# DLRM tower: written-out loops, a third one-hot buffer, and direct placement of the second set of looked-up features

**Profile.** How to read it: one execution, slowest core, us unless ns; L and a number is a source line. 1 busy time by engine, 2 the same in 40 slices (tenths; PEclk the granted TensorE clock), 3 DMA queues, 4 the chain that set the end, 5 groups by cost and what they waited for, 6 DMA issues and landing times.

```text
span 417.6 us, 12681 instructions
## 1 busy us (share of the span) xinstructions
PE 329.5 (79%) x5364; PEld 258.3 (62%) x5364; DVE 231.2 (55%) x373; ACT 152.3 (36%) x264; POOL 280.2 (67%) x299
## 2 busy tenths in 40 slices
PE   0239777669799978978899978688889978857976
PEld 0126555557577756856687657466677757646875
DVE  1638999708917890379637861639628871230220
ACT  2113413456043615425152525125142516351442
POOL 2777777777777777777777777777777777760010
PEclk9977989859999999989999999869999999975999
DMA  4555754522532253223522262223522232230010
GB/s 129 165 174 164 201 157 116 128 54 63 159 79 69 62 138 105 65 54 91 155 53 72 69 176 57 66 59 89 150 60 65 62 85 53 66 81 17 14 23 5
DMA packets 30728, 38.12 MB, mean 91 GB/s; under 512 B 9194, under 2 KB 23697, under 8 KB 30676
## 3 DMA queue, kind: packets, MB, share of 16 engines
q0 software_dynamic: 9312, 18.94, 17.4%
q1 hardware_dynamic: 19866, 15.80, 14.4%
q10 hardware_dynamic: 1498, 2.58, 1.8%
HBM read 34.20 MB, written 0.01 MB: 82 GB/s over the span
## 4 chain that ended last, share of the span: by engine, by line
PE 54%; DVE 24%; issue 9%; DMA 8%; ACT 4%; SPq 1%; DVEq 0%; ACTq 0%
DVE onehot L466 20%; PE looked_ps L345 14%; PE gram_ps L371 14%; PE mlp_ps L403 12%; DMA ids_wide<-ids_looked 7%; PE mlp_ps L415 6%; PE turned L357 6%; ACT embT L545 3%; DVE embT L217 3%; PE mlp_ps L423 2%; DVE parts L484 1%; SPq L225 1%; ACT staged L538 1%; DMA z<-gram 1%; ACT gram L207 0%
## 5 line engine op out<-in xcount | busy, mean ns | idle before, releaser
L316 POOL DMA_INDIRECT rows<-tbl,ids_now x288 | 276.3, 959 | 95.4 <-issue 81.7
L466 DVE TENSOR_SCALAR onehot<-ids_wide,row_number 128x513 fp32r<-128x513 int32 x256 | 172.6, 738 | 54.7 <-PE looked_ps L345 35.6
L345 PE MATMUL looked_ps<-onehot,parts 125*128 125x512 f32 x512 | 146.4, 433 | 52.4 <-DVE parts L484 31.0
L345 PEld LDWEIGHTS looked_ps<-onehot,parts 125*128 125x128 f32 x512 | 99.8, 205 | 85.8 <-DVE onehot L466 29.4
L217 DVE COPY embT<-turned 128x512 f32<-128x512 f32 (+2 forms) x84 | 48.9, 588 | 108.0 <-PE turned L357 107.9
L207 ACT COPY gram<-gram_ps 27x432 f32<-27x432 f32 x124 | 63.3, 510 | 74.9 <-PE gram_ps L371 73.8
L371 PE MATMUL gram_ps<-embT 128*27 128x27 f32 x4096 | 57.9, 200 | 29.3 <-issue 18.5
L371 PEld LDWEIGHTS gram_ps<-embT 128*27 128x27 f32 x4096 | 48.6, 111 | 44.7 <-issue 39.5
L538 ACT COPY staged<-looked_ps 128x512 f32<-128x512 f32 x32 | 18.5, 586 | 98.0 <-PE looked_ps L345 82.2
L403 PE MATMUL mlp_ps<-z,w 126*128 126x256 f32 (+1 forms) x216 | 49.4, 365 | 1.7 <-DMA z<-gram 1.7
L357 PE MATMUL turned<-identity,rows 128*128 128x128 f32 x288 | 48.5, 283 | 2.6 <-issue 2.0
(11 more groups left out here) (20 smaller groups left out, 44.1 us busy)
## 6 DMA issues: line engine op xcount, KB each, us to landing
ids_wide<-ids_looked SPq DMA_DIRECT2D x32, 256.5 KB, 4.9
rows<-tbl,ids_now POOLq DMA_INDIRECT x288, 4.0
gram<-tbl SPq DMA_DIRECT2D x4, 500.0 KB
bottom<-bottomT SPq DMA_DIRECT2D x8, 128.0 KB
gram<-tbl ACTq DMA_DIRECT2D x2, 500.0 KB
staged<-tbl ACTq DMA_DIRECT2D x2, 500.0 KB
z<-gram SPq DMA_DIRECT2D x7, 78.0 KB
w<-W ACTq DMA_DIRECT2D x1, 512.0 KB
```

Source lines behind the costliest of these rows:

```text
L316: pool.indirect_dma_start(rows[p][:, GATHERED.index(f), :], None, tables[f - 1], bass.IndirectOffsetOnAxis(ap=ids_now[:, slot, f - 1:f], a ...
L345: mm = pe.matmul(looked_ps[n % 2][:], parts[0:VROWS, n, part, HALF_CHUNKS * half + c, :], onehot[half][0:VROWS, c, 0:WIDE], start=(half == ...
L466: ins = dve.tensor_scalar(onehot[half][:, c, :], ids_wide[:, n % SET, :, 0:RUN], row_number[:, k:k + 1], None, ALU.is_equal)
```

**Old kernel.**

| | before |
|---|---|
| timed runs, median (lowest to highest) | 416.54 us (415.06 to 419.09) |
| profiled execution, its own time | 419.39 us |
| profiled execution, span | 417.6 us |
| mean granted TensorE clock | 0.935 of full speed |
| TensorE matmul (PE) busy | 329.5 us, 79% |
| VectorE (DVE) busy | 231.2 us, 55% |
| ScalarE (ACT) busy | 152.3 us, 36% |
| GpSimd (POOL) busy | 280.2 us, 67% |

**Reference program.**

```python
e = jnp.stack([tbl_0[ids[:, 0]], ..., tbl_25[ids[:, 25]]], axis=1)   # (2048, 26, 128)
all_emb = jnp.concatenate([r_bottom_output[:, None, :], e], axis=1)  # (2048, 27, 128)
gram = jnp.einsum('bfd,bgd->bfg', all_emb, all_emb)
z = gram[:, _TRIU_I, _TRIU_J]                                        # 351 pairs
h = jnp.concatenate([z, r_bottom_output], axis=1)                    # 479 columns
h = jnp.maximum(h @ W_top1 + b_top1, 0.0)                            # 512
h = jnp.maximum(h @ W_top2 + b_top2, 0.0)                            # 256
y = h @ W_top3                                                       # 1
```

**Modification.**

- The loops over wide tiles 2 and 3 of the TensorE, VectorE, ScalarE and SyncE programs are written out. GpSimd's loop stays.
- There are three one-hot buffers instead of two. VectorE fills three ahead, for the second set while it handles the second tile of the first set's pair, and for the next wide tile's first set likewise in the pair before it. Before, only the second set had two filled ahead in this way.
- The sets are regrouped. The second set's result goes from PSUM to `embT` for the first pair directly and, for the second pair, through a `staged` tile of half the width. The semaphore `lookup_placed` counts once per set.
- The first identifier load is split in two. ScalarE, after each staging, issues the loads of the wide rows of identifiers that SyncE issued. The last two table loads go through SyncE once earlier tables' places are free, in place of loads into `staged` at the start.

The diff, cut to its core:

```diff
-LOOKED_UP = (8, 12, 17, 19, 20, 22, 24, 26)
+
+
+SETS = ((12, 22, 19, 20), (8, 17, 26, 24))
+LOOKED_UP = SETS[0] + SETS[1]
...
+WIDE_SLOTS = 4
+BUILT = 3
...
-        onehot = [sb(f"onehot{b}", [P, HALF_CHUNKS, WIDE + 1], F32R) for b in range(2)]
+        ids_wide = sb("ids_wide", [P, WIDE_SLOTS, RUNS, RUN + 1], I32)
+        onehot = [sb(f"onehot{b}", [P, HALF_CHUNKS, WIDE + 1], F32R) for b in range(BUILT)]
         parts = sb("parts", [P, NL, PARTS, VCHUNKS, P], F32R)
-        staged = sb("staged", [P, NL, WIDE])
+        staged = [sb("staged0", [P, len(SETS[0]), WIDE]), sb("staged1", [P, len(SETS[1]), PAIR])]
...
+        AHEAD = BUILT
 
         def halves_of(k):
 
-            return [(n, half) for n in range(SET * k, SET * (k + 1)) for half in range(2)]
+            return [(n, half) for n in range(FIRST[k], FIRST[k + 1]) for half in range(2)]
+
+        def built(q, n, half):
+
+            return 2 * (NL * q + n) + half
...
         def first_turns(n):
 
-            p, slot = n // SET, n % SET
-            return [(p, g) for g in range(NG) if 1 + g * (SET - 1) // NG == slot]
+            return [(p, g) for p in range(2) for g in range(NG) if (1, NL - 4)[p] + g // 2 == n]
...
+        def load_wide(engine, q, n):
+            engine.dma_start(ids_wide[:, n % WIDE_SLOTS, :, 0:RUN],
+                             ids_looked[0:1, bass.ds(RUNS * RUN * (NL * q + n), RUNS * RUN)]
+                             .to_broadcast([P, RUNS * RUN]).rearrange("p (r c) -> p r c", r=RUNS)
+                             ).then_inc(wide_loaded[n % WIDE_SLOTS], 16)
...
-            sp.dma_start(ids_now[:], ids[0:SLOTS * P, :].rearrange("(t p) f -> p t f", p=P)
-                         ).then_inc(first_ids_loaded, 16)
-            for n in range(SET):
-                load_wide(0, n, True)
-                load_small(sp, len(FIRST_BY_ACT) + n)
+            sp.dma_start(ids_now[:, 0, :], ids[0:P, :]).then_inc(first_ids_loaded[0], 16)
+            sp.dma_start(ids_now[:, 1:SLOTS, :], ids[P:SLOTS * P, :].rearrange("(t p) f -> p t f", p=P)
+                         ).then_inc(first_ids_loaded[1], 16)
+            for n in range(WIDE_SLOTS):
+                load_wide(sp, 0, n)
+                load_small(sp, SMALL_BY_ACT + n)
+            for n in range(SMALL_BY_ACT + WIDE_SLOTS, SMALL_SLOTS):
+                load_small(sp, n)
...
+            for n in range(SMALL_SLOTS, NL):
+                sp.wait_ge(low_cast, n - SMALL_SLOTS + 1)
+                load_small(sp, n)
...
-            with sp.Fori(2, NWIDE) as q:
+            for q in range(2, NWIDE):
                 for k in range(2):
                     j = 2 * q - 3 + k
                     pack(j, 2 * j + 2, b=k)
-                    for n in range(SET * k, SET * (k + 1)):
-                        load_wide(q, n)
...
-                    pe.wait_ge(looked_staged, NL * q + n - 1)
+
+                    pe.wait_ge(looked_staged, NL * q + n - (1 if n > 0 else 0))
...
-                                       onehot[half][0:VROWS, c, 0:WIDE], start=(half == 0 and c == 0 and part == 0),
+                                       onehot[built(q, n, half) % BUILT][0:VROWS, c, 0:WIDE], start=(half == 0 and c == 0 and part == 0),
...
-            with pe.Fori(2, NWIDE) as q:
+            for q in range(2, NWIDE):
...
-                if not (first and n == 0):
-                    dve.wait_ge(looked_up, 2 * (NL * q + n) + half - 1)
+                dve.wait_ge(wide_loaded[n % WIDE_SLOTS], 16 * (NL // WIDE_SLOTS * q + n // WIDE_SLOTS + 1))
+                h = built(q, n, half)
+                if h >= BUILT:
+                    dve.wait_ge(looked_up, h - BUILT + 1)
                 for c in range(HALF_CHUNKS):
...
-                if k == 0:
+                if (q, k) == (1, 0):
...
-                    if k == 0 and 2 <= g < 2 + AHEAD:
-                        build_onehot(q, *halves_of(1)[g - 2])
+                    if 2 <= g < 2 + AHEAD:
+                        if k == 0:
+                            build_onehot(q, *halves_of(1)[g - 2])
+                        elif k == 1 and q + 1 < NWIDE:
+                            build_onehot(q + 1, *halves_of(0)[g - 2])
...
-            with dve.Fori(2, NWIDE) as q:
+            for q in range(2, NWIDE):
...
-            def stage_lookup(q, n, first=False):
+            def stage_lookup(q, n, first=False, load=None):
+
+                k = SET_OF[n]
                 if not first:
                     act.wait_ge(lookup_placed, 2 * NPLACES * q)
-                elif n >= NL - STAGED_ROWS * (NL - SMALL_SLOTS):
-                    act.wait_ge(low_cast, NL - (NL - 1 - n) // STAGED_ROWS)
                 act.wait_ge(looked_up, 2 * (NL * q + n + 1))
-                act.copy(staged[:, n, :], looked_ps[n % 2][:]).then_inc(looked_staged, 1)
-
+                if k == 0:
+                    act.copy(staged[0][:, n, :], looked_ps[n % 2][:]).then_inc(looked_staged, 1)
+                else:
+                    place = act.copy(embT[:, :, LOOKED_UP[n]], looked_ps[n % 2][:, 0:PAIR])
+                    if n == NL - 1:
+                        place.then_inc(lookup_placed, 1)
+                    act.copy(staged[1][:, n - FIRST[1], :], looked_ps[n % 2][:, PAIR:WIDE]).then_inc(looked_staged, 1)
+                if load is not None:
+                    load_wide(act, load, (n + WIDE_SLOTS) % NL)
 
             def place_lookups(q, b, k):
-                act.wait_ge(looked_staged, NL * q + SET * (k + 1))
+                act.wait_ge(looked_staged, NL * q + FIRST[k + 1])
                 for n, features in PLACES[k]:
                     step = features[1] - features[0] if len(features) > 1 else 1
-                    act.copy(embT[:, :, features[0]:features[-1] + 1:step],
-                             staged[:, n:n + len(features), PAIR * b:PAIR * (b + 1)].rearrange("p n s -> p s n")
-                             ).then_inc(lookup_placed, 1)
+                    at = PAIR * b if k == 0 else 0
+                    place = act.copy(embT[:, :, features[0]:features[-1] + 1:step],
+                                     staged[k][:, n:n + len(features), at:at + PAIR].rearrange("p n s -> p s n"))
+                place.then_inc(lookup_placed, 1)
...
                     place_lookups(q, 0, 0)
-                    for n in range(SET, NL):
-                        stage_lookup(q, n)
-                    place_lookups(q, 0, 1)
+                    for n in range(FIRST[1], NL):
+                        if n + WIDE_SLOTS < NL:
+                            stage_lookup(q, n, load=q)
+                        else:
+                            stage_lookup(q, n, load=q + 1)
                 else:
                     for m in range(2):
                         place_lookups(q - 1 if q is not None else NWIDE - 1, 1, m)
                     if q is not None:
-                        for n in range(SET):
-                            stage_lookup(q, n)
+                        for n in range(FIRST[1]):
+                            stage_lookup(q, n, load=q)
 
             for h in range(HALVES):
                 move_gram(0, 0, h, True)
@@ -619,7 +628,7 @@
             mlp(0, 0, grams_of=1, first=True)
             look_up_phase(2, 1, 1)
             mlp(1, PAIR, grams_of=2)
-            with act.Fori(2, NWIDE) as q:
+            for q in range(2, NWIDE):
```

More of the change, by code:

```diff
@@ L37 @@
 NL = len(LOOKED_UP)
-SET = NL // 2
-assert NL % 4 == 0
+FIRST = [0, len(SETS[0]), NL]
+SET_OF = [0] * len(SETS[0]) + [1] * len(SETS[1])
 PLACES = []
 for k in range(2):
-    n, copies = SET * k, []
-    for run in evenly_spaced(LOOKED_UP[SET * k:SET * (k + 1)], SET):
+    n, copies = 0, []
+    for run in evenly_spaced(SETS[k], NL):
         copies.append((n, run))
@@ L47 @@
     PLACES.append(copies)
-NPLACES = sum(len(copies) for copies in PLACES)
+NPLACES = 2
 QUAD = 32
@@ L55 @@
 SLOTS = 4
+WIDE_SLOTS = 4
+BUILT = 3
+assert NL % WIDE_SLOTS == 0
 RUNS = 3
@@ L92, in tower @@
     SMALL_SLOTS = F * PAIR // (VCHUNKS * P)
-    STAGED_ROWS = VCHUNKS * P // WIDE
-    assert VCHUNKS % 2 == 0 and STAGED_ROWS * WIDE == VCHUNKS * P
-    assert NL - STAGED_ROWS * (NL - SMALL_SLOTS) > 1
+    assert VCHUNKS % 2 == 0
     PACKED = 16 * len(TRIPLES)
@@ L111, in tower @@
         row_number = sb("row_number", [P, VCHUNKS])
-        ids_wide = sb("ids_wide", [P, SET, RUNS, RUN + 1], I32)
-        onehot = [sb(f"onehot{b}", [P, HALF_CHUNKS, WIDE + 1], F32R) for b in range(2)]
+        ids_wide = sb("ids_wide", [P, WIDE_SLOTS, RUNS, RUN + 1], I32)
+        onehot = [sb(f"onehot{b}", [P, HALF_CHUNKS, WIDE + 1], F32R) for b in range(BUILT)]
         parts = sb("parts", [P, NL, PARTS, VCHUNKS, P], F32R)
-        staged = sb("staged", [P, NL, WIDE])
+        staged = [sb("staged0", [P, len(SETS[0]), WIDE]), sb("staged1", [P, len(SETS[1]), PAIR])]
         bottom = [sb(f"bottom{b}", [P, PAIR]) for b in range(2)]
@@ L124, in small @@
         def small(n):
[L126 to L129, removed]
+            return in_gram[:, n % SMALL_SLOTS]
```

(45 more changed lines are left out.)

**Forecast.** TensorE and VectorE set the pace, GpSimd's gathers cap the gain. Steady part 14 + 6 (loop edges) + 3 (placement) - 4 = 19 us, with start-up 3 us 22, cut to about 16: 401 us, range 395 to 410.

**After the run.**

| | before | after |
|---|---|---|
| timed runs, median (lowest to highest) | 417.18 us (415.06 to 419.09) | 395.44 us (395.12 to 397.84) |
| profiled execution, its own time | 419.39 us | 397.84 us |
| profiled execution, span | 417.6 us | 396.0 us |
| mean granted TensorE clock | 0.935 | 0.948 |

What follows compares the result with a forecast made beforehand.

Steps and rivals of the forecast that it cites:

- the gathers cap the gain: GpSimd's 288 gathers, one each 1.25 us, the last landing near 378 us, limit what TensorE can gain before waiting for rows.
- the cap stood at 17 us: Last transpose at 395.1 us, last gather landing near 378: TensorE gains only some 17 us; sum of 22 cut to about 16.
- splitting the first identifier load: At the start, may let GpSimd's gathers begin 1 or 2 us earlier.
- Start-up, 3 us: Two table loads of 0.5 MB leave the front of the queues, estimated at 3 us less waiting.
- The third buffer, 14 us of one-hot waits less: Steady part: building moves to VectorE's idle time in the dense layers; of TensorE's 19.6 us one-hot waits, 5.6 us stay.
- Three builds before the last placement, 4 us put back: VectorE's builds ahead of each pair's last placement delay the first set's grams: 2 us per occurrence, 4 us in all.
- The loop edges, 6 us: TensorE's waits without a visible releaser at the loop edges, 2.8 and 3.7 us, estimated 6 us in all, go.
- The strongest way to the other side, 421 us: Extra builds delay transposes and grams in every pair, written-out code brings fetch stalls: 421 us; slower by over 1% 0.04.

**Why the prediction was right, and where its terms were off.**

The prediction was 401 us, range 395 to 410, faster; 395.44 us came out, at the low edge of the range. Its outline held: TensorE's steady-state waits go, the start-up gets shorter, and GpSimd's gathers cap the gain. Several terms were off, and they partly cancelled.

**The main cause of the measured outcome.** TensorE waits less from three sources, and GpSimd's chain of gathers then decides how much of that counts. With the gathers thinned, so that they don't hold TensorE up, the kernel took 389.6 us, 26.4 us less than the kernel before (416.01 us). Three parts of this were measured. The loads of the start alone, put into the kernel before, saved 7.6 us (408.44 us; ratio 0.979, interval 0.973 to 0.985). The loops written out alone saved about 7 us (ratio 0.983, interval 0.976 to 0.990). The third one-hot buffer was worth 4 to 9 us with the gathers thinned. That makes 19 to 24 of the 26.4 us. The rest, some 3 to 8 us, would be left for filling ahead for the first set, placing the second set straight from PSUM, and the smaller traffic of the thinned gathers; these were not run apart. What the placement took away is in the trace: TensorE's wait for ScalarE's placements went from 7.9 to 0.8 us. With all gathers the kernel takes 395.44 us: the gathers' pace takes 5.8 us back.

**That the gathers cap the gain: right, and shown.** The prediction read 288 gathers, one each 1.25 us, with hardly a wait for TensorE, as a chain that TensorE could catch up with. It did: the last transpose began 21.4 us after the last gather's issue before, and 4.0 us after it now, the time that the rows take to land, and TensorE waits 8.2 us for rows. With two gathers per tile left out the kernel took 389.6 us, 5.8 us less. With the first gather 4.7 us later and all else the same it took 400.17 us, 4.7 us more. The engine that was idle 28.5 us at the end of the kernel before, and had no part in the chain of waits that ended last, has 15% of that chain in the kernel after and with TensorE sets its end. The Trainium skill, "DMA: Bandwidth & Descriptors", section "SWDGE vs HWDGE vs iDMA", says that for DMAs issued from GpSimd a core of that engine computes the descriptors in software; the trace agrees with a cost on the issuing side, as each gather keeps GpSimd busy for 0.94 us and 1.25 us pass from one to the next in every kernel here, while the busy share of the DMA engines ranges from 0.2 to 0.7 between slices.

**That the cap stood at 17 us: the size was off.** The prediction gave splitting the first identifier load 1 or 2 us. The first gather moved from 10.8 to 6.1 us and the last from 373.7 to 367.8 us. With the load in one piece the kernel took 400.17 us, close to the forecast of 401 us. This term alone, 4.7 us, is most of the 5.6 us between forecast and result. That the rest came out so close is partly luck: the sum before the cap was 22 us, and with the gathers thinned the gain was 26.4 us, so the start-up and the loops were sized too low, and the cap kept it from showing.

**Start-up, 3 us: mis-sized.** It alone is worth 7.6 us. The prediction counted two table loads of 0.5 MB less at the front of the queues. It didn't read VectorE's gaps in the start-up, 11.67, 6.43 and 0.84 us behind loads of the wide identifiers. After the change only the first is left, 10.83 us. With only the loads of the start changed, these gaps fell from 18.9 to 13.2 us in sum, and the first dense-layer matmul began 6.8 us earlier. The kernel after begins it 13.4 us earlier (102.7 instead of 116.1 us); what gave the further 6.6 us was not run apart.

**The third buffer, 14 us of one-hot waits less: right as a wait, wrong as time.** TensorE's waits for one-hots fell from 19.6 to 4.6 us; 5.6 us were forecast to stay. But with two buffers all of them are back (21.6 us) and the kernel takes 397.95 us. The 2.5 us between two and three buffers isn't clear of noise. With the gathers thinned the step from three to two buffers is 7 to 9 us (389.6 to 396.65 and 398.42 us), or 4 to 6 us after the 3.1 us by which the kernel before was slower on the chip that ran the two-buffer kernel with fewer gathers. So the cap hides some 2 to 6 us of it. About half of the one-hot waits saved goes into the new wait of the next point: with the gathers thinned, 16.2 us of one-hot waits less came with 7.7 us of waits for placements.

**Three builds before the last placement, 4 us put back: real, and bigger.** Two waits of 2 us were forecast. There are two of 2.9 us and four more of 0.8 to 1.0 us, 9.3 us in all; with two buffers it is 0.5 us. The clock adds to it. In the kernel after TensorE stood for 2.9 us up to 163.7 us, waiting for the last placement, and the granted clock then fell (columns: bounds, length, busy time of PE, PEld, DVE, ACT and POOL with their instructions, granted clock, DMA share, GB/s):

```profile
160.00:164.00 4.00, 1.11 (x39) 0.38 (x37) 3.78 (x9) 0.54 (x2) 3.04 (x4) 1.00 0.20 54
164.00:168.00 4.00, 3.90 (x124) 3.15 (x109) 0.00 (x0) 2.05 (x4) 3.08 (x4) 0.64 0.23 57
```

With two buffers the same phase has no gap above 1.1 us, and full clock:

```profile
164.00:168.00 4.00, 3.60 (x114) 2.17 (x113) 2.73 (x7) 0.84 (x2) 3.06 (x4) 1.00 0.20 55
```

A granted clock of 0.5 is the lower of the engine's two levels, 1.2 GHz against 2.4 GHz; 0.64 is a mix of the two within the stretch. The Trainium skill, "TensorE: Matmul & The Clock Gate", Part 1, says that the array is held at the lower level by default and that activity releases it; the trace agrees in that the granted clock fell behind this gap in the kernel after, and was 0.94 in the next 4 us, in which TensorE was busy for 3.9 us.

**The loop edges, 6 us: right in kind, a little low.** In the kernel before TensorE stood 2.8 and 3.7 us without a releaser, the second time where the loop came round, and the granted clock was 0.57 and 0.50 in the 4 us after them. With only the loops written out the kernel was 7 us shorter (4 to 10 us), the longer gap is gone, the shorter one is 1.8 us, and the wait without a releaser fell from 18.5 to 11.2 us. The Trainium skill, "Runtime: NRT & Kernel Launch", section "Instruction fetch mechanics", says that a taken branch to a target outside the fetched window stops the engine until it has been fetched, and that straight code is fetched ahead; the run agrees in that the gap goes with the branch. It doesn't go to zero: the kernel after still has 14.2 us of such waits, 5.2 us of it in one piece from 71 to 76 us, among the first gram matmuls. Their cause wasn't tried.

**The strongest way to the other side, 421 us.** Its first half, later grams behind the extra builds, took place and cost less than the one-hot waits it replaced. Its second half, stalls of written-out code, didn't: with only the loops written out the waits without a releaser were 11.2 us instead of 18.5 us.

**What to carry to other kernels.**

Look for an engine that hardly waits, even if no chain of waits passes through it: the distance from its last instruction to the instruction that uses it bounds what the rest can gain, and an earlier start of its first instruction moves that bound. Gains add up until that distance is used and then hide one another, so a part that is worth 4 to 9 us can look worth 2.5 us when it is taken out of the finished kernel. Buffers filled ahead cost something too: check what stands behind the extra builds on the filling engine.

**What the runs showed of the hardware.**

An idle stretch of TensorE of two to four microseconds was paid more than once. In the kernel before, after a gap of 3.73 us, the granted clock was 0.50 for the 8 us from 270 to 278 us, and eight lookup matmuls took 3.78 us against 2.14 us at full clock; after a gap of 2.79 us at 177.6 us it was 0.57 for the 4 us from 180 us on. With only the loads of the start changed, a gap of 2.01 us at 170.7 us was followed by 0.61 for the 4 us from 174 us on. With two buffers TensorE had 22 one-hot waits of at most 0.9 us each between 120 and 340 us, and no slice in that stretch shows a granted clock under 0.9. So in these traces many short waits cost what they lasted, and one long one cost more. The written-out loops show it in the sum: the waits without a releaser fell by 7.3 us (18.5 to 11.2 us), three other waits of TensorE grew by 4.4 us together (one-hots 19.6 to 20.9, ScalarE's placements 7.9 to 9.7, table parts 31.0 to 32.3 us), and its busy time, which stretches at the lower clock, fell from 329.5 to 324.2 us.

Back-to-back gathers of 128 rows of 512 bytes have a pace of their own on GpSimd: 0.94 us busy and 0.30 us until the next in all eight kernels, so that 288 of them take some 360 us.
